# One-hots of slots on VectorE, probabilities copied ahead of the choice, roots as powers on GpSimd and the first norm on ScalarE, in a sorted GELU mixture of experts

**Trace summary.** The page is one execution under the profiler, slowest core; times in us unless marked ns, Lnnn a source line. Parts: engine busy times, 40 slices in busy tenths (PEclk is TensorE's granted clock), DMA queues, the critical chain, the costliest instruction groups (busy, mean ns, idle before and its releaser), DMA issues. The chain is left out here.

```text
span 1504.3 us, 22957 instructions
## 1 busy us (share of the span) xinstructions
PE 1282.9 (85%) x7029; PEld 779.3 (52%) x7029; DVE 994.9 (66%) x2815; ACT 768.7 (51%) x1653; POOL 612.4 (41%) x824
## 2 busy tenths in 40 slices
PE   4899999999998979927679999978856996899898
PEld 1223333333335879813346655657656776677633
DVE  7778888888884846567778775347732114677586
ACT  1467677767774025554656644335410443466454
POOL 3442343343221134188443334421167425563056
PEclk7899999999999989958899999988878557899999
DMA  5211111111102612211222223202100222000001
GB/s 152 66 43 35 54 54 41 47 48 40 44 23 69 171 29 63 48 34 45 64 52 62 58 57 63 61 8 74 29 15 16 64 52 63 18 19 1 1 21 36
DMA packets 88460, 72.97 MB, mean 49 GB/s; under 512 B 21155, under 2 KB 75371, under 8 KB 88339
## 3 DMA queue, kind: packets, MB, share of 16 engines
q1 hardware_dynamic: 82687, 61.08, 15.7%
q0 software_dynamic: 4544, 9.32, 2.4%
q10 hardware_dynamic: 1108, 1.11, 0.3%
HBM read 51.60 MB, written 18.37 MB: 47 GB/s over the span
## 5 line engine op out<-in xcount | busy, mean ns | idle before, releaser
L706 DVE TENSOR_REDUCE a_nm<-a_aps 128x1 f32<-128x512 f32 x512 | 330.1, 686 | 71.5 <-PE a_aps L426 71.4
L666 ACT ACTIVATE a_prob<-a_sps 128x512 f32<-128x512 f32 x512 | 269.9, 599 | 118.5 <-PE a_sps L439 118.2
L426 PE MATMUL a_aps<-a_K,a_Q 96*128 96x512 bf16 x512 | 189.5, 396 | 26.6 <-DMA a_K<-k_parts 25.2
L1589 POOL TENSOR_TENSOR p_h<-p_sl,p_t 128x512 f32<-128x512 f32 x72 | 102.0, 1425 | 154.4 <-ACT p_sl L1882 97.2
L439 PE MATMUL a_sps<-a_Q,a_K 99*128 99x512 bf16 x512 | 155.8, 384 | 1.3 <-ACT a_prob L666 1.3
L449 PE MATMUL a_ops<-a_prob,a_Vg 128*32 128x512 f32 x1024 | 136.8, 608 | 0.0
L426 PEld LDWEIGHTS a_aps<-a_K,a_Q 96*128 96x128 bf16 x512 | 50.3, 98 | 150.8 <-DVE a_nm L706 89.5
L104 POOL CAST a_ms<-a_mr 16x128 bf16<-16x128 f32 x32 | 9.0, 281 | 225.7 <-ACT a_mr L623 225.7
L1662 PE MATMUL p_up_a<-x_normT,p1w_w 128*128 128x512 f32 x144 | 77.9, 623 | 14.8 <-ACT p_sl L1882 12.2
L439 PEld LDWEIGHTS a_sps<-a_Q,a_K 99*128 99x128 bf16 x512 | 50.1, 99 | 63.7 <-ACT a_prob L666 33.9
L1882 ACT ACTIVATE p_sl<-p_up_a 128x512 f32<-128x512 f32 x72 | 42.2, 592 | 71.6 <-PE p_up_b L1664 70.7
(11 more groups left out here) (772 smaller groups left out, 2942.0 us busy)
## 6 DMA issues: line engine op xcount, KB each, us to landing
p_G<-gates_by_expert SPq DMA_DIRECT2D x30, 512.0 KB, 9.2
a_Q<-q_parts SPq DMA_DIRECT2D x192, 32.0 KB
a_K<-k_parts SPq DMA_DIRECT2D x31, 96.0 KB
q_parts<-a_partsq SPq DMA_DIRECT2D x7, 384.0 KB, 2.8
k_parts<-a_partsk SPq DMA_DIRECT2D x7, 384.0 KB, 2.8
token_outputs<-m0e_y SPq DMA_DIRECT2D x39, 64.0 KB
chosen_outputs<-c_y SPq DMA_DIRECT2D x39, 64.0 KB
m0w_w<-in_L_ffn_W SPq DMA_DIRECT2D x1, 2048.0 KB
```

Of the source, the lines that this page charges most:

```text
L426: nc.tensor.matmul(aps[n % 3][:, :], Q[0:MAX, head, q * P:(q + 1) * P], K[0:MAX, head, :], start=True, stop=True).then_inc(a_ready, 1)
L666: nc.scalar.activation(prob[u % 2][:, j, q, :], sps[n % 3][:, :], ACT.Exp).then_inc(p_done, 1)
L706: nc.vector.tensor_reduce(nm[u % 2][:, s:s + 1], aps[n % 3][:, :], AX.X, ALU.max, negate=True).then_inc(a_used, 1)
L1589: nc.gpsimd.tensor_tensor(h[c % 2][:, j, :], sl[u % 3][:, :], t[u % 3][:, :], ALU.mult).then_inc(h_done, 1)
```

**Timings so far.**

- time, median of 3 runs: 1510.51 us
- the profiled execution's own time, and its span: 1506.35 us, 1504.3 us
- mean granted TensorE clock of the profiled execution: 0.898
- busy: TensorE, VectorE, ScalarE, GpSimd: 85%, 66%, 51%, 41% of the span
- copies of probabilities begin, consecutive chunks: 1013.78, 1027.05, 1040.49, 1053.77, 1065.41, 1080.32, 1094.38 us
- granted clock from 1012 to 1068 us, and to 1106.2 us: 0.91, 0.73
- from the end of the last norm to the read of the token list: 1106.2 to 1152.3 us
- expert tiles: about 1160 to 1247 us

**Reference program.**

```python
n1 = (x - mean(x)) / sqrt(var(x) + 1e-5)                       # first norm
x = x + softmax(causal(q(n1) @ k(n1).T)) @ v(n1) @ wo + bo     # attention, residual
n2 = (x - mean(x)) / sqrt(var(x) + 1e-5)                       # second norm
e = argmax(n2 @ Wg + bg)                                       # expert of each token
y = gelu(n2 @ W1[e] + b1[e]) @ W2[e] + b2[e]                   # only that expert
```

**Patch.**

1. GpSimd no longer makes one-hots of slots. VectorE makes one per tile, not two, chunk by chunk within the loop (`mark_slots`); the weights for tile number and row are put on the one-hots of tiles instead (VectorE multiplies for the number, ScalarE for the row). `find_tokens` then needs one matmul per tile, and the two halves are added on VectorE. The locating is in five groups instead of three.
2. VectorE copies the turned probabilities ahead of measuring and choosing; TensorE turns them ahead of the logits, and ranks earlier in the step.
3. The root of the second norm, on ScalarE with two table loads around it, becomes a power on GpSimd; the reciprocal on VectorE goes.
4. The first norm goes from VectorE to ScalarE.
5. Filler matmuls (`keep_busy`) are counted anew, and `name_experts` goes behind the token list.

```diff
-    GROUPS = ((0, 4), (4, 7), (7, 8))
+    GROUPS = ((0, 2), (2, 4), (4, 6), (6, 7), (7, 8))
...
# GpSimd
-            def mark_slots(g):
-                pool.wait_ge(lo_done, g + 1)
-                for q in range(TC * GROUPS[g][0], TC * GROUPS[g][1]):
-                    nc.gpsimd.tensor_scalar(by_number[:, q, :], slot_b[:, :], lo[:, q:q + 1], float(P * q),
-                                            ALU.is_equal, ALU.mult)
-                    nc.gpsimd.tensor_scalar(by_part[:, q, :], slot_b[:, :], lo[:, q:q + 1], part[:, :],
-                                            ALU.is_equal, ALU.mult).then_inc(pool_hot, 1)
+            def root(c):
+                pool.wait_ge(measured, c + 1)
+                wait_for(pool, xn2_done, c - 2)
+                nc.gpsimd.tensor_scalar(var1[c % 2][:, :], net.stat[:, tiles(c), 1], LN_EPS, None, ALU.add).then_inc(var_shifted, 1)
+                pool.wait_ge(var_shifted, c + 1)
+                nc.gpsimd.tensor_tensor(rs1[c % 2][:, :], var1[c % 2][:, :], minus_half[:, :], ALU.pow).then_inc(std1_done, 1)
...
                 if front(s + 4):
                     add_bias(s + 4)
+                if front(s + 1):
+                    root(s + 1)
                 if here(s):
                     count_on(s)
...
-                if s == 5:
-                    mark_slots(0)
-            mark_slots(1)
...
# TensorE
-                    nc.tensor.matmul(ids, by_number[:, q, :], in_tile[:, q, :], start=(q == 0), stop=False)
-                    last = nc.tensor.matmul(ids, by_part[:, q, :], in_tile[:, q, :], start=False, stop=(q == NT - 1))
+                    last = nc.tensor.matmul(ids, in_slot[:, q, :], in_tile[:, q, 0:2, :].rearrange("p a n -> p (a n)"),
+                                            start=(q == 0), stop=(q == NT - 1))
...
                 if front(s + 1):
                     weigh(s + 1)
+                if here(s - 1) and s < B - 1:
+                    if s - 1 == 0:
+                        pe.wait_ge(tables_made, 1)
+                    rank(s - 1)
                 if here(s):
-                    if s == B - 1:
+                    if s >= B - 2:
+                        pe.wait_ge(v_done, B)
                         keep_busy(nc, net, idle, 8)
                     turn_second(s)
+                if s == B - 1:
+                    rank(s - 1)
                 if front(s + 3):
                     values(s + 3)
+                if front(s + 2):
+                    turn_prob(s + 2)
                 if here(s):
                     logits(s)
-                if front(s + 2):
-                    turn_prob(s + 2)
...
-            keep_busy(nc, net, idle, 12)
+            keep_busy(nc, net, idle, 10)
             sizes()
             rank(B - 1)
-            keep_busy(nc, net, idle, 30)
+            keep_busy(nc, net, idle, 24)
             find_tokens()
             pe.wait_ge(token_ready, 1)
-            keep_busy(nc, net, idle, 24)
+            keep_busy(nc, net, idle, 20)
...
# ScalarE
+            def normal_first(c):
+                act.wait_ge(shift_done, 1)
+                wait_for(act, x1_turned, c - 2)
+                for k in range(TC):
+                    n = TC * c + k
+                    last = nc.scalar.activation(xn1[c % 2][:, k, :], net.x[:, n, :], ACT.Identity, scale=net.rstd[:, n:n + 1],
+                                                bias=shift1[:, n:n + 1])
+                last.then_inc(xn1_done, 1)
...
                 if front(s + 3):
                     copy_first(s + 3)
+                if front(s + 4):
+                    normal_first(s + 4)
+                if front(s + 3):
                     copy_queries_and_keys(s + 3)
...
-                if front(s + 1):
-                    root(s + 1)
-                    if front(s + 3):
-                        nc.scalar.preload_act_table(ACT.Exp)
+            for i in range(4):
+                part_ = slice(i * NT // 4, (i + 1) * NT // 4)
+                act.wait_ge(tile_marked, i + 1)
+                nc.scalar.activation(in_tile[:, part_, 1, :], in_tile[:, part_, 2, :], ACT.Copy,
+                                     scale=part[:, :]).then_inc(parts_put, 1)
...
# VectorE
+            def mark_slots(c):
+                for q in range(TC * c, TC * (c + 1)):
+                    last = ts(in_slot[:, q, :], slot_b[:, :], lo[:, q:q + 1], None, ALU.is_equal)
+                last.then_inc(slots_done, 1)
...
+                if s == 3:
+                    v.wait_ge(tables_made, 1)
+                    locate(0)
+                    mark_slots(0)
+                if s == 4:
+                    mark_slots(1)
                 if s == 5:
-                    locate(0)
+                    locate(1)
+                    mark_slots(2)
+                if s == B - 2:
+                    mark_slots(3)
                 if s == B - 1:
-                    locate(1)
-                if front(s + 4):
-                    normal_first(s + 4)
+                    locate(2)
+                    mark_slots(4)
                 if front(s + 1):
                     add_attention(s + 1)
+                if front(s + 2):
+                    copy_prob(s + 2)
+                if front(s + 1):
                     measure(s + 1)
                 if here(s):
                     choose(s)
-                if front(s + 2):
-                    copy_prob(s + 2)
+            mark_slots(5)
+            locate(3)
+            mark_slots(6)
             place_experts()
-            locate(2)
+            locate(4)
             place_tokens()
-            mark_slots(2)
-            name_experts()
+            mark_slots(7)
             v.wait_ge(ids_ready, 1)
-            nc.vector.tensor_copy(token[:, :], ids).then_inc(token_ready, 1)
+            nc.vector.tensor_reduce(tid[:, :], ids.rearrange("p (a n) -> p n a", a=2), AX.X, ALU.add)
+            v.drain()
+            nc.vector.tensor_copy(token[:, :], tid[:, :]).then_inc(token_ready, 1)
+            name_experts()
```

More of the change, by code:

```diff
@@ L2508, in causal_and_gelu @@
         w, b1 = p.sb("w", [P, E, P + 2 * D + 1]), p.sb("b1", [P, E])
-        std = p.sb("std", [P, NT])
+        std, shift1 = p.sb("std", [P, NT]), p.sb("shift1", [P, NT])
         xn1, xc, qk, kT, V = two("xn1", [TC, D]), two("xc", [S]), two("qk", [S]), two("kT", [S], H), two("V", [TC, D])
@@ L2512, in causal_and_gelu @@
         PT = [two(f"PT{k}", [(TC - k) * P]) for k in range(TC)]
-        bst1, std1 = two("bst1", [TC, 6]), two("std1", [TC])
+        bst1, var1, rs1, minus_half = two("bst1", [TC, 6]), two("var1", [TC]), two("rs1", [TC]), p.sb("minus_half", [P, TC])
         xn2, xT = two("xn2", [TC, D]), two("xT", [S])
@@ L2521, in causal_and_gelu @@
         past, of_tile = p.sb("past", [1, N, E - 1]), p.sb("of_tile", [1, N])
-        by_number, by_part = p.sb("by_number", [P, NT, P], BF), p.sb("by_part", [P, NT, P], BF)
-        in_tile = p.sb("in_tile", [P, NT, N], BF)
+        number, number_b = p.sb("number", [P, NT]), p.sb("number_b", [P, NT, N], BF)
+        in_slot, in_tile = p.sb("in_slot", [P, NT, P], BF), p.sb("in_tile", [P, NT, 3, N], BF)
+        tid = p.sb("tid", [P, N])
         token, expert_of = p.sb("token", [P, N], I32), p.sb("expert_of", [1, N], I32)
@@ L2528, in causal_and_gelu @@
         tps, vps, ups, tps2, kps = p.ps("tps"), p.ps("vps"), p.ps("ups"), p.ps("tps2"), p.ps("kps")
-        idle, ids = vps[:, 0:P], sps[2][:, 0:N]
+        idle, ids = vps[:, 0:P], sps[2][:, 0:2 * N]
         xps, hps, yps = sps[0:2], (tps, vps), (ups, tps2)
@@ L2542, in causal_and_gelu @@
             p.sem(n) for n in ("lg_ready", "lg_taken", "oh_done", "filled", "tables_made", "cum_zeroed", "cum_done"))
-        ranked, rank_taken, sized, lo_done, pool_hot, vector_hot, tile_marked, ids_ready, token_ready = (
-            p.sem(n) for n in ("ranked", "rank_taken", "sized", "lo_done", "pool_hot", "vector_hot", "tile_marked", "ids_ready",
+        ranked, rank_taken, sized, slots_done, tile_marked, numbers_put, parts_put, ids_ready, token_ready = (
+            p.sem(n) for n in ("ranked", "rank_taken", "sized", "slots_done", "tile_marked", "numbers_put", "parts_put", "ids_ready",
                                "token_ready"))
+        halves_set, var_shifted, shift_done = (p.sem(n) for n in ("halves_set", "var_shifted", "shift_done"))
         x_loaded, y_stored = ([p.sem(f"{n}{i}") for i in range(k)] for n, k in (("x_loaded", NX), ("y_stored", NY)))
@@ L2633, in _ @@
             pool.sem_inc(x_biased, 1)
+            pool.sem_inc(measured, 1)
+            nc.gpsimd.memset(minus_half[:, :], -0.5).then_inc(halves_set, 1)
+            pool.wait_ge(halves_set, 1)
+            root(0)
             io = dict(allow_small_or_imprecise_dtypes=True)
@@ L2641, in _ @@
             nc.gpsimd.iota(tile[:, :], pattern=[[1, N]], base=0, channel_multiplier=0, **io)
+            nc.gpsimd.iota(number[:, :], pattern=[[P, NT]], base=0, channel_multiplier=0, **io)
```

(51 more changed lines are left out.)

**Predicted.** It took GpSimd, making two one-hots per tile, to bound the stage's end: 46 us becoming 17 saves 29, with the loop at 0 give or take 4 and the expert clock unchanged, giving 1482 us, range 1462 to 1493.

**Outcome.** Run time went down by 2.3%.

The changed kernel takes 1477.69 us (median of 10 runs, 1469.13 to 1481.6) against 1509.26 us for the kernel before on the same chips (10 runs, 1503.47 to 1516.66): a ratio of 0.9774, with a 95% interval of 0.9746 to 0.9803.

The account below looks back on a forecast made before the run.

Parts of the forecast that it names:

- The two waits of VectorE in the tail: End of the stage: VectorE's 16.22 us idle and its later wait for token numbers both close, 17 us instead of 46.
- Turning, copying and logits: Between the end of the last norm and the last choice: about 2.8 us remain.
- The rest: From last choice to token list: tile table 9.2 less some 2, marking 3.2, locating 1.3, products 1.6, sum about 1 us.
- twelve one-hots: Marking of the other twelve tiles on VectorE after the last norm: 0.263 us each, 3.2 us.
- the last products: Four products near the end of the stage, ahead of the token numbers: estimated 1.6 us.
- sum and cast: Last work ahead of the token numbers, at the end of the stage: about 1 us.
- The price of the engines: Marking of slots: GpSimd pays 0.828 us for one of its two one-hots, VectorE 0.263 us for the simple one.
- The count that waits behind the marking: End of the stage: VectorE idles 16.22 us since chunk 6's rank needs a count GpSimd runs only behind sixteen tiles' marking.
- The loop ahead of the tail: Loop over chunks: gains and losses of the new order and moved work together 0, give or take 4 us.
- The expert tiles: Phase after the token list: granted clock expected to stay at 0.50.
- one chance in five of a higher clock: Expert tiles: the shorter wait keeps the clock up and another 20 us or more go; held at one in five.

**Why the prediction was right.**

**The main cause.** The time fell by 31.6 us, and 27.6 us of it, as the two traces show, in one place, the tail: the stretch from the last norm of the stage to the read of the token list, 46.0 us before and 18.4 after. The cause is the amount of marking, the making of one-hots of slots: two weighted one-hots per tile became one plain one, its weights moved to the one-hots of tiles. With one per tile left on GpSimd and begun only behind the loop's last count, the tail took 21.1 us; begun chunk by chunk, 18.5 us, as with VectorE; with a second one-hot per tile added there, 29.3 us.

**The two waits of VectorE in the tail and the sum: right.** The forecast was that both would close, 46 us becoming 17. The trace shows 18.4. Two terms were off against each other, which is luck in the sum. Turning, copying and logits ahead of the last choice were put at 2.8 us; from the end of the last norm to that choice it took 6.6 us, because filler matmuls held TensorE 4.2 us past the end of the norm. The rest was put at 14.3 us and took 11.8: twelve one-hots took VectorE 2.2 us and not 3.2, since four in a row take 0.73 us and not four times 0.263; the last products took 0.5 us and not 1.6; sum and cast 0.5 and not 1.

**The price of the engines: right in the rows, but not the reason.** The forecast set 0.828 us on GpSimd against 0.263 on VectorE "for the simple one". The first is the one-hot weighted with the row; the second is not the plain one of the changed kernel but the one weighted with the tile number, which took GpSimd 0.716 us. So kind of work and engine were mixed. The plain one takes GpSimd 0.62 us and VectorE 0.25 on the mean, yet where it is made changes the tail by 0.1 us, because GpSimd has time for 32 plain ones and not for 56 or 64. The Trainium skill's GPSIMD Engine Reference, Engine selection, in its row on elementwise add, multiply and max, calls one-input work on GpSimd roughly line-rate. These rows, 619 and 247 ns, show a factor of 2.5 for this comparison, and by busy time (19.8 and 5.9 us for 32) one of 3.4.

**The count that waits behind the marking: only part.** The forecast began with it: VectorE idled because a rank needed a count that GpSimd ran only behind sixteen tiles of marking. With the counts put ahead of ten of these tiles and nothing else changed, VectorE's idle stretch fell from 16.22 to 2.42 us, but the tail only from 46.0 to 38.4: the wait for the list grew from 11.00 to 19.08 us.

**The loop ahead of the tail: mis-sized.** The forecast held gains and losses of the new order (probabilities copied ahead of the choice and turned ahead of the logits) to cancel, 0 give or take 4 us; the loop went from 112.5 to 106.4 us, 6.1 shorter. The step that failed was to count only who waits for whom. By that count the forecast was right: a step, from one copy of probabilities to the next, takes 11.64 us before and 11.70 after where the granted clock is 1.00. But the other five steps before ran at 0.76 to 0.87 and took 13.3 to 14.9 us, and four in a row after ran at 1.00. With copying and turning put back behind choice and logits, steps again took 13.3 us at 0.87 and the loop 116.2 us instead of 106.4. With the root of the second norm put back on ScalarE the loop took 107.8 us, two of its six steps at 1.00. Over all kernels profiled, the loop took 106.2 to 109.8 us in the new order (five) and 112.4 to 116.2 in the old (three). So the order was needed: the work taken off the engines alone did not shorten the loop. Whether the order alone would have done it is open, since the first norm was not put back on VectorE.

How the order keeps the clock up is argued and not shown. In the old order TensorE waits 1.4 to 2.6 us in one piece for the copy, in the four steps at 1.00 of the new one 0.6 and 1.1 us apart. The Trainium skill's TensorE: Matmul & The Clock Gate, in the section HAM oscillation — how this bites in real kernels, describes a loop that falls back to the low clock at every step, its bursts of matmuls being parted by waits for transfers. The steps at 0.87 are like it in that a wait parts the bursts, but the page's waits are longer than its bursts, and these are shorter than theirs (11.5 us busy in a step of 13.3). Nor does the wait alone settle it: with the old order put back, a wait of 1.80 us stood in a step at 0.87 and one of 1.80 us in the next step at 1.00, and one execution in the new order fell to 0.65 with waits of 1.12 and 0.24 us.

**The expert tiles: right.** They stayed at 0.50, 93.9 us before and 92.7 after. The one chance in five of a higher clock did not come true.

**The time.** 1482 us was forecast and 1477.69 measured: the loop's 6.1 us were missing from the sum, and the tail gave 1.4 us less than the 29 in it.

**What to carry to other kernels.**

When an engine behind the critical path holds up two waits, ask first how much work it has left from the moment its input is there. Moving the counts ahead in GpSimd's queue shortened the first wait here from 16.22 to 2.42 us and lengthened the second from 11.00 to 19.08; halving its work, with the counts ahead, took the stretch from 46.0 us to 21.1 on the same engine and to 18.4 on VectorE. When steps of one loop differ in length, set the granted clock beside each before naming a dependence: steps of the same matmuls took 11.7 us at 1.00 and 14.8 us at 0.65. After shortening a tail, count the filler matmuls anew against the new waits: they are taken in order like any work, and here they held the last turning up by 4.2 us. What fewer of them would do to the clock was not run.

**What was not expected of the hardware.**

- A power on GpSimd, 128x4 values, takes 1.04 us, less than one table load of ScalarE (1.28 us), of which a root in the old place costs two; yet with the root put back the loop was only 1.4 us longer, which is within the 106.2 to 109.8 us that loops of the new order took.
- GpSimd's plain one-hot took 0.58 us where GpSimd worked through the loop's marking and up to 0.88 us on the mean of the last four tiles, while VectorE was making the one-hots of tiles. These took VectorE 0.47 us each in the changed kernel, and one of them 0.56 beside GpSimd's marking. In the kernel before, one weighted one-hot took GpSimd 1.72 us instead of 0.79 in the 1.76 us in which VectorE made the one-hots of tiles. That the two engines slow each other down fits these rows; no run parts them.
- The granted clock of the loop varies where TensorE's instruction order is the same: the steps from 1041 to 1081 us ran at 1.00 in the changed kernel, and in the kernel that marked on GpSimd behind the loop two of them ran at 0.65 and 0.75, its loop 3.6 us longer than with marking by chunks. The changed kernel itself had mean clocks of 0.898 to 0.910 over its executions, and took 1481.6 to 1469.1 us.
